# v's and f's results kept in sorted order and gathered by their readers; f's tiles gathered by a token list; one more batch's factors in the first stage

## What was changed

v's and f's sorted result tiles are stored by plain transfers into `sorted_y` as they become complete, and are not scattered back. Their readers gather them by each token's slot, kept in `back`: `token_attention` gathers v's rows, `second_attention` gathers f's rows with an accumulating transfer onto `x`. f's input rows are stored in token order during `token_attention`, f's stage builds a list of the token in each slot (one-hot matrices and 32 small matrix products) and gathers its 16 tiles by it. f's bias rows of seven batches are added in `token_attention`, those of the last batch stay in f's stage. The first stage prepares seven batches' factors rather than six, the last two ahead of its last root, and VectorE does the last batch's two final products.

```diff
                         x_z = core.x[:, z * ST:(z + 1) * ST, :]
-                        do.mark(pool.tensor_tensor(x_z, x_z, b_out[:].unsqueeze(1)
-                                                   .to_broadcast(wide), ALU.add))
+                        biased = pool.tensor_tensor(x_z, x_z, b_out[:].unsqueeze(1)
+                                                    .to_broadcast(wide), ALU.add)
+                        if z < B - 1:
+                            do.mark(biased)
+                        else:
+                            biased.then_inc(last_biased, 1)
+                            for n in range(NEXT - 2, NEXT):
+                                next_factors(n)
                         released(pool, o_sb, z)
                         root(1, o_var, o_rs, z)
+                        if z == B - 1:
+                            return
                         reached(pool, o_sb, z)
                         do(pool.tensor_tensor(out[:], out[:], g_out[:].unsqueeze(1)
                                               .to_broadcast(wide), ALU.mult))
                         pool.tensor_tensor(x_z, x_z, out[:], ALU.add).then_inc(done.s, 1)
                     if ST <= i + 3 < B:
                         factors(i + 3)
-                    if 0 <= i - 4 < NEXT:
+                    if 0 <= i - 4 < NEXT - 2:
...
+                    if z == B - 1:
+                        x_z = core.x[:, z * ST:(z + 1) * ST, :]
+                        reached(dve, o_sb, z)
+                        dve.wait_ge(last_biased, 1)
+                        do(dve.tensor_tensor(out[:], out[:], g_out[:].unsqueeze(1)
+                                             .to_broadcast([P, ST, D]), ALU.mult))
+                        dve.tensor_tensor(x_z, x_z, out[:], ALU.add).then_inc(done.s, 1)
...
 
-NEXT = B - 2
+NEXT = B - 1
...
         self.added = core.lasting_sem("last_biases_added")
 
-    def pool_ahead(self, pool):
-        for t in range(NT):
+    def add(self, pool, b):
+        for t in range(b * ST, (b + 1) * ST):
             pool.indirect_dma_start(
                 self.core.x[:, t, :], None, self.core.dram["group_b2"],
                 bass.IndirectOffsetOnAxis(self.leaf_i[:, t, 3:4], 0),
                 compute_op=ALU.add).then_inc(self.added, 16)
 
+    def pool_ahead(self, pool):
+        self.add(pool, B - 1)
...
+                def gather():
+
+                    pool.iota(column_i[:], pattern=[[1, P]], base=0, channel_multiplier=0
+                              ).then_inc(column_in, 1)
+                    pool.wait_ge(core.rows_out, 16 * B)
+                    pool.wait_ge(token_in, NT)
+                    for t in range(NT):
+                        pool.indirect_dma_start(
+                            xs[t][:, 0:D + 1], None, core.rows_f,
+                            bass.IndirectOffsetOnAxis(token_i[:, 0, t:t + 1], 0)
+                            ).then_inc(tile_in[t], 16)
...
                 if route:
                     route.pool(pool)
-                for f in range(nf):
-                    place(f)
+                    for f in range(nf):
+                        place(f)
+                else:
+                    gather()
                 for f in range(nf):
                     if f + 1 == nf:
                         if route:
                             pool.wait_ge(route.leaves_known, 1)
                         beside.pool_ahead(pool)
-                    pool.drain()
-                    give_back(f)
-                for t in range(NT):
-                    for n, part in enumerate(stored):
-                        pool.wait_ge(part[t], 16 * len(range(n, nf, 2)))
+                    if f + 1 < nf:
+                        pool.drain()
+                        give_back(f)
+                for part in stored:
+                    for t in range(NT):
+                        pool.wait_ge(part[t], 16)
...
                             pair(f + 1, j)
+                if not route:
+                    for t in range(NT):
+                        sp.wait_ge(tile_in[t], 16)
                 beside.sync_ahead(sp)
+                for t in range(NT):
+                    sp.wait_ge(y_sb, no(nf - 1, last_unit(t)) + 1)
+                    sp.dma_start(core.sorted_y[t * P:(t + 1) * P, :],
+                                 ys[(nf - 1) % 2][:, t * D:(t + 1) * D]).then_inc(y_out, 16)
+                sp.wait_ge(y_out, 16 * NT)
...
 
+                def number_tokens():
+
+                    dve.wait_ge(column_in, 1)
+                    do.mark(dve.tensor_copy(column[:], column_i[:]))
+                    do(dve.tensor_scalar(tile_no[:], leaves.token_no[:], leaves.row_no[:, 0:1],
+                                         None, ALU.subtract))
+
+                def locate():
+                    tile, place = tile_row[:, 0], tile_row[:, 1]
+                    do(dve.tensor_scalar(tile, slot[:, 0, :], -HALF_K, 1.0 / P, ALU.add, ALU.mult))
+                    do(dve.tensor_scalar(tile, tile, ROUND, ROUND, ALU.add, ALU.subtract))
+                    do.mark(dve.scalar_tensor_tensor(place, tile, -float(P), slot[:, 0, :],
+                                                     ALU.mult, ALU.add))
+                    do(dve.tensor_tensor(is_tile[:], tile.unsqueeze(2).to_broadcast([P, NT, NT]),
+                                         column[:, 0:NT].unsqueeze(1).to_broadcast([P, NT, NT]),
+                                         ALU.is_equal))
+                    do.mark(dve.tensor_tensor(tile_id[:], is_tile[:],
+                                              tile_no[:].unsqueeze(2).to_broadcast([P, NT, NT]),
+                                              ALU.mult))
+                    do(dve.tensor_scalar(row_id[:], is_tile[:], leaves.row_no[:, 0:1], None,
+                                         ALU.mult))
+                    half = NT // 2
+                    for n in range(2):
+                        q = slice(n * half, (n + 1) * half)
+                        dve.tensor_tensor(is_row[:, q],
+                                          place[:, q].unsqueeze(2).to_broadcast([P, half, P]),
+                                          column[:].unsqueeze(1).to_broadcast([P, half, P]),
+                                          ALU.is_equal).then_inc(numbered, 1)
+                    dve.wait_ge(found_ps, 1)
+                    dve.tensor_copy(token_i[:, 0, :], psZ[:, 0:NT]).then_inc(token_in, NT)
+
                 def token(f, t):
...
                     for k in range(2):
                         starts(0, k)
+                    number_tokens()
+                    for k in range(2):
+                        slots(0, k)
+                    locate()
                     for k in range(2):
                         steps(0, k)
-                    for k in range(2):
-                        slots(0, k)
...
+                def find_tokens():
+                    pe.wait_ge(count_in, 1)
+                    for t in range(NT):
+                        if t % (NT // 2) == 0:
+                            pe.wait_ge(numbered, 1 + t // (NT // 2))
+                        pe.matmul(psZ[:, 0:NT], is_row[:, t, :], tile_id[:, t, :],
+                                  start=(t == 0), stop=False)
+                        last = pe.matmul(psZ[:, 0:NT], is_row[:, t, :], row_id[:, t, :],
+                                         start=False, stop=(t == NT - 1))
+                    last.then_inc(found_ps, 1)
...
-                    for n, f in enumerate("qkv"):
+                    for n in range(2):
                         sp.dma_start(qkv[b % SLOTS4][:, n, :, :],
                                      core.results[n][b * S:(b + 1) * S, :]
                                      .rearrange("(t p) d -> p t d", p=P)).then_inc(qkv_in[b % SLOTS4], 16)
+
+                def store(b):
+                    sp.wait_ge(y_sb, b + 1)
+                    sp.wait_ge(g_sb, b + 1)
+                    sp.dma_start(core.rows_f[b * S:(b + 1) * S, :]
+                                 .rearrange("(t p) d -> p t d", p=P),
+                                 rows[:, b * ST:(b + 1) * ST, 0:D + 1]).then_inc(core.rows_out, 16)
...
+                    if b >= 2:
+                        store(b - 2)
+                for b in range(B - 2, B):
+                    store(b)
 
             @block.gpsimd
             def _(pool):
-                for b in range(biases.AHEAD, B):
+                def gather_values(b):
                     if b >= SLOTS4:
-                        pool.wait_ge(whole, b - SLOTS4 + 1)
-                    biases.gather(pool, b)
+                        pool.wait_ge(o_ps, b - SLOTS4 + 1)
+                    for t in range(ST):
+                        pool.indirect_dma_start(
+                            qkv[b % SLOTS4][:, 2, t, :], None, core.sorted_y,
+                            bass.IndirectOffsetOnAxis(core.back[:, b * ST + t:b * ST + t + 1], 0)
+                            ).then_inc(v_in[b % SLOTS4], 16)
+
```

(91 more changed lines are left out.)

17 lines of the change are left out of this document (9 added, 8 removed).

## The program it belongs to

```python
def _fff(x, nw, nb, w1, b1, w2, b2, act):      # q, k, v, f: one tree each
    node = 0
    for _ in range(8):                          # 255 nodes, 256 leaves
        logit = einsum('bsd,bsd->bs', x, nw[node]) + nb[node]
        node = 2 * node + 1 + (logit > 0)
    leaf = node - 255
    h = act(einsum('bsd,bsdl->bsl', x, w1[leaf]) + b1[leaf])
    return einsum('bsl,bsld->bsd', h, w2[leaf]) + b2[leaf]

xn = (x - mean) / sqrt(std + 1e-5)
q, k, v = _fff(xn, ...), _fff(xn, ...), _fff(xn, ...)     # relu
y = xn + softmax(q @ k.T / 16) @ v
x = x + y + _fff(y, ...)                                  # f, gelu
x = x + cross_attention(layernorm(x), context)
```

## Baseline

| | us |
|---|---|
| median of 3 runs | 1480.68 |
| the profiled execution | 1480.83 |
| its span | 1479.1 |
| TensorE matmul busy | 1218.1 (82%) |
| TensorE weight load busy | 888.6 (60%) |
| VectorE busy | 893.4 (60%) |
| ScalarE busy | 549.1 (37%) |
| GpSimd busy | 456.7 (31%) |
| `t_bias` gather, issue to landing | 5.5 |
| `results_v`, `results_f` scatter, issue to landing | 2.4 |
| `c_found` load of 256 KB, issue to landing | 3.9 |

### Its profile

How to read it: one execution, slowest core, us unless ns; L and a number is a source line. 1 busy time by engine, 2 the same in 40 slices (tenths; PEclk the granted TensorE clock), 3 DMA queues, 4 the chain that set the end, 5 groups by cost and what they waited for, 6 DMA issues and landing times. The chain is left out here.

```text
span 1479.1 us, 24594 instructions
## 1 busy us (share of the span) xinstructions
PE 1218.1 (82%) x7168; PEld 888.6 (60%) x7172; DVE 893.4 (60%) x2560; ACT 549.1 (37%) x1073; POOL 456.7 (31%) x596
## 2 busy tenths in 40 slices
PE   1278799999975788898849459599999869999997
PEld 1176577777764676677638347466666545555554
DVE  7998988998711476675627427445565325444534
ACT  2115465555421225676613246124434331212110
POOL 2237344454454054616365183301100000000000
PEclk9657999999996999999969879779999789999999
DMA  9000000000001724957169063700000000000000
GB/s 276 2 2 1 1 1 1 1 1 2 0 1 22 207 92 130 337 167 260 48 218 320 28 149 84 207 1 1 1 2 2 1 1 1 14 0 14 0 15 15
DMA packets 88198, 97.08 MB, mean 66 GB/s; under 512 B 19657, under 2 KB 72395, under 8 KB 88077
## 3 DMA queue, kind: packets, MB, share of 16 engines
q1 hardware_dynamic: 77324, 70.33, 15.6%
q0 software_dynamic: 10752, 25.27, 5.4%
HBM read 76.60 MB, written 18.96 MB: 65 GB/s over the span
## 5 line engine op out<-in xcount | busy, mean ns | idle before, releaser
L3157 ACT ACTIVATE m_silu<-m_psG 128x512 f32<-128x512 f32 x48 | 28.7, 597 | 215.2 <-PE m_psU L3297 215.2
L3226 DVE TENSOR_TENSOR m_act<-m_silu,m_psU 128x512 f32<-128x512 f32 x48 | 33.0, 688 | 124.7 <-ACT m_silu L3157 109.6
L2737 DVE TENSOR_REDUCE c_max<-c_psA 128x8 f32<-128x2048 f32 x32 | 73.4, 2293 | 56.5 <-PE c_psA L2883 56.5
L2075 PE MATMUL gq_psH<-gq_xT,gq_w 128*128 (+1 forms) x564 | 96.6, 295 | 5.0 <-ACT gq_w L1844 2.5
L2075 PEld LDWEIGHTS gq_psH<-gq_xT,gq_w 128*128 128x128 f32 x564 | 76.0, 195 | 30.2 <-issue 26.7
L3297 PE MATMUL m_psG<-m_xnT,m_gate 128*128 128x512 f32 x192 | 92.3, 604 | 1.2 <-ACT m_xnT L3142 1.2
L2085 PE MATMUL gq_psY<-leaf_w,gq_hT 128*128 (+1 forms) x282 | 87.2, 392 | 4.7 <-DVE gq_hT L1966 4.3
L3297 PE MATMUL m_psU<-m_xnT,m_up 128*128 128x512 f32 x192 | 90.2, 592 | 0.0
L2655 ACT ACTIVATE c_probT<-c_psA 128x2048 f32<-128x2048 f32 x32 | 60.1, 1878 | 61.5 <-PE c_psA L2917 61.5
L755 DVE MATCH_REPLACE8 s_product_a_rest<-a_top,s_product_a_rest 128x256 f32<-128x256 f32 x192 | 76.1, 409 | 0.0
L1966 DVE SCALAR_TENSOR_TENSOR gq_hT<-gq_xT,unit_leaf,gq_act 128x128 f32<-128x128 f32 x141 | 49.7, 353 | 42.9 <-ACT gq_act L1852 34.4
(11 more groups left out here) (515 smaller groups left out, 2965.6 us busy)
## 6 DMA issues: line engine op xcount, KB each, us to landing
leaf_w<-in_group_w SPq DMA_DIRECT2D x128, 128.0 KB, 4.7
leaf_w<-in_group_w SPq DMA_DIRECT2D x64, 256.0 KB, 5.4
gq_x<-sorted_x_v SPq DMA_DIRECT2D x16, 130.0 KB, 4.9
gq_x<-sorted_x_k SPq DMA_DIRECT2D x16, 129.5 KB, 4.4
gq_x<-sorted_x_q SPq DMA_DIRECT2D x16, 129.0 KB, 3.0
gf_x<-sorted_x_f SPq DMA_DIRECT2D x16, 129.0 KB, 3.5
a_w<-in_L_xattn_W SPq DMA_DIRECT2D x2, 1024.0 KB, 13.1
t_qkv<-results_q SPq DMA_DIRECT2D x8, 256.0 KB, 3.5
```

The costliest lines, as they stand in the source:

```text
L2075: last = pe.matmul(psH[n % 2][:, 0:P], w1[n % 3][:, c, :], xT[:, c, bass.ds(g * -P + u * P, P)], start=(c == 0), stop=(c == DC - 1))
L2737: dve.tensor_reduce(out[:, :, :, SUM_ROW], psA[:], AX_X, ALU.max).then_inc(maxes.s, 1)
```

## Expected

Where the change acts, GpSimd's indirect transfers, about 1.26 us each, were taken to set the pace, not arithmetic. Terms -6 -7 +4 -12 -6 sum to -27 us, so 1454 us, between 1442 and 1468.

## Measured

New time over old: 0.9843, so faster.

The changed kernel takes 1458.69 us (median of 4 runs, 1456.73 to 1462.51) where the kernel before takes 1480.61: a ratio of 0.9843, 95% interval 0.9804 to 0.9882, or 21.9 us less. On the chip of the last three experiments the same kernel came to 0.9882 (0.9848 to 0.9916), 17.5 us less.

A forecast was written before the change was run, and what follows sets the result against it.

The forecast's parts named there:

- First stage: End of the first stage: the last two batches' factors fit into GpSimd's 11.8 us idle time; 6 us less.
- End of the q, k, v stage: After v's last sums: plain stores of finished tiles follow the sums closely, instead of scatters; 7 us less.
- Attention: Attention: GpSimd issues 8 transfers a batch instead of 6, then fourteen bias adds of 1.9 us; 4 us more.
- Start of f's stage: Start of f's stage: TensorE's first tile at 852 on the old time scale, not 866.25; net 12 us less.
- The estimate of the list: Start of f's stage: finding the token list costs some 5 us.
- the deduction of some 2 us: f's stage: sixteen gathers at 1.26 us feed TensorE slower than it could go, within the net 12 us less.
- End of f's stage: After f's last sums: plain stores 7 us less, accumulating gathers of 1.9 us each 1 us back; 6 us less.

The follow-up runs named there:

- the last three experiments: On another chip: the changed kernel again, 1463.1 us; it with f's results scattered to token order again, 1464.59 us; it with the first stage's part undone, 1467.15 us.

## Review

### Why the prediction was right in direction and range, and where its terms missed

The prediction said 27 us less, 1454 us, between 1442 and 1468; it came out 21.9 us less, 1458.7. The direction and the range held. Of its five terms two were right, and three were mis-sized, in both directions.

The main cause of the gain is the start of f's stage. GpSimd needs 1.26 us for each of sixteen indirect transfers. Before, all sixteen scatters had to be issued, the last at 861.3, and land before the first sorted tile could be loaded; now each gather brings one tile, and TensorE starts after the first. From the stage's start to TensorE's first tile it took 29.7 us before and takes 13.1 now. With the scatter and the load of sorted tiles put back alone the wait was 29.4 us and the kernel took 0.9977 (0.9948 to 1.0005) of the time before, against 0.9843 and 0.9882 for the changed kernel in two sets of runs: most of the gain.

- First stage, predicted 6 us less: right, for the stretch. GpSimd had waited 11.8 us before the last root, and two batches' factors went into that wait. The stretch from its add of batch 6 to the next stage fell from 30.1 to 23.6 and 24.6 us in two traces. With this part alone undone it was 30.3 us, and the kernel ran at 0.9912 of before against 0.9882 with it, on the same chip; these two are too near to tell apart.
- End of the q, k, v stage, predicted 7 us less: right. From the last sum of v to attention it took 11.4 us and takes 3.4: a plain store of a tile lands in 1.7 us and needs no turn at GpSimd.
- Attention, predicted 4 us more: the step that failed. It is 13.4 us more, 103.8 us from its first work to f's stage where it was 90.3. Two things make it up. (a) 5.9 us: the next stage starts 6.7 us after GpSimd has issued the last of fourteen accumulating bias transfers. The prediction priced their issue (1.9 us each) and named no time behind it. The last one landed by 826.6, 2.7 us after its issue ended; for 4 us more no engine and no transfer is seen at work, and what fills them stays open. With all sixteen adds moved to f's stage, which has room for them, the gap after VectorE's last work fell from 6.9 to 1.2 us. The kernel then took 0.9821 of before, too near 0.9843 to call the time faster. (b) 7.5 us: v's gathers between the bias gathers. The prediction had seen GpSimd's 8 transfers of 1.26 us a batch against a batch period of 8 us, but compared only the last batch's arrival with the old schedule, as if the old slack of the earlier batches were still there and the engines would catch up. GpSimd issued without a pause from the start, 52 gathers in 70.4 us or 1.35 us each, and was through with the last batch's biases 65.2 us after the stage's start, not 60. VectorE waited 7.5 us for biases in two batches. With v scattered again those waits are gone, attention lasts 89.0 us, and the kernel's ratio is 0.9843: the 8 us that v's store saves at one stage's end its gathers spend again in the next.
- Start of f's stage, predicted 12 us less: 16.6 less to the first tile and 16.2 to the last sum. The estimate of the list (5 us) was right at 5.1 us. Half of the miss is the start itself: it was put at 852 on the old time scale, and 13.1 us after the stage's start is 849.7 there. The other half is the deduction of some 2 us for gathers that feed TensorE too slowly: the stage's work after the first tile takes 58.0 us where it took 57.6. The stage's first thirteen units follow each other at 1.43 us in both traces, slower than a transfer each 1.26 us.
- End of f's stage, predicted 7 us less and 1 us back: 7.0 less and 9.5 back. The gathers that accumulate onto the tokens land late: the first statistics stand 10.3 us after the stage's start, 4.0 before. The prediction priced this at 1 us, from an issue of 1.9 us each, where VectorE waited 7.0 us for them to land; and it left out that TensorE, idle for 8.0 us behind that wait, came back at a lower clock. With f scattered to token order again the kernel takes 0.9883 of before, against 0.9882 on the same chip.

TensorE's clock over attention and over the start of the second attention up to its first maximum, changed kernel and then the kernel before (columns: busy us of PE, PEld, DVE, ACT and POOL with instruction counts, granted clock, DMA share, GB/s):

```profile
...
726.90:823.80 96.90, 73.38 (x384) 60.47 (x384) 52.57 (x131) 27.69 (x65) 76.56 (x66) 0.85 0.83 240
...
906.20:929.10 22.90, 14.08 (x52) 10.48 (x52) 6.81 (x17) 2.27 (x5) 10.08 (x13) 0.62 0.84 231
...
```

```profile
...
746.30:835.40 89.10, 67.89 (x384) 56.66 (x384) 51.41 (x115) 26.78 (x65) 42.26 (x36) 0.89 0.68 222
...
935.30:948.80 13.50, 11.11 (x52) 8.36 (x52) 6.94 (x18) 2.28 (x5) 6.40 (x11) 0.85 0.97 278
...
```

The first line of each is attention, the second the start of the second attention: 52 matmuls in both, 14.08 us of TensorE at a granted clock of 0.62 against 11.11 us at 0.85, 3 us more for the same work. It lies in the 36 matmuls behind the wait, 8.63 us at 0.61 (919.6 to 929.1) where before they took 5.45 us at 1.00 (942.4 to 948.8), and is the 3.2 us by which the stretch from the first statistics to the first maximum grew, 12.6 against 9.4. The Trainium skill, "TensorE: Matmul & The Clock Gate", Part 1, says that the engine's idle state is the lower of its two clocks, 1.2 instead of 2.4 GHz; the lower share after the 8.0 us of waiting agrees.

In attention the share of the transfer engines' time in use rose from 0.68 to 0.83. The Trainium skill, "DMA: Bandwidth & Descriptors", Issuing engines are not separate DMA queues, says that transfers run on the same sixteen engines whichever engine issues them. That sharing alone does not lengthen attention: with v scattered again the share was 0.88 and attention lasted 89.0 us, as before. What that kernel lacks is the sixteen gathers of v in GpSimd's row of transfers. TensorE's granted clock, 0.85 where it had been 0.89, was 0.86 with v scattered, so it is not the cause either.

The sum, by the traces: -6.5, -8.0, +13.4, -16.2, -7.0 and +9.5 make -14.8 us on the first chip, and the same stretches make -15.4 on the other, while the measured medians fell by 21.9 and 17.5. The rest is in code that the change does not touch or hardly touches: in the first trace 2.9 us before the add of batch 6, 2.0 in the q, k, v stage, 5.8 in the second attention after its first maximum, and 1.3 the other way in the last stage. Such stretches vary from trace to trace: the first-to-last-maximum stretch was 218.1 to 224.9 us in nine traces, the low values and the high ones both with changed kernels. The first of these is not the change's: in the changed kernel's trace on the other chip the add of batch 6 stands at 442.9, where it stood at 442.8 before. How much of the rest the change brings about was not shown. That the total came out in the range is partly luck. The prediction's 27 was nearer the measured 21.9 than its terms were to theirs: one term 9 us too hopeful and another 8.5, against one 4 us too modest and about 7 us that it had not forecast.

### What to carry to other kernels

Where an engine must issue a row of indirect transfers, let the consumer start after the first: gather tile by tile by an index list, rather than scatter everything and load it back; here that was worth some 16 us, the 5 us for the list already taken off. A plain store in place of a scatter saves the scatter's tail, but the gather has to be issued somewhere: price its issue, its landing and the wait behind it in the stage that reads, and put it where GpSimd has slack. Transfers that only have to be done much later belong in a stage that outlasts them, not at the end of one whose barrier waits for them.

### What the runs showed of the hardware that was not expected

An accumulating indirect transfer of a 128 KB tile keeps GpSimd busy 1.53 to 1.83 us and takes 4.6 us (bias rows) and 5.8 us (f's results) at the median to land, a plain gather of the same size 0.95 and 2.7 us. The landing depends on what else is under way: the same bias adds at the end of attention landed in 3.7 to 3.8 us with f's tiles scattered and loaded, and in 6.9 us at the median with v scattered to token order. The profile by source line (GpSimd's instructions, their durations in ns, then issue to landing), for the bias adds, f's results and the tile gathers:

```profile
...
L1672 POOL DMA_INDIRECT x_tokens<-in_group_b,leaf_rows x16: 1531/1540/1832, 797.8 to 862.9; - x16
...
DMA to landing us min/median/max: 3.8/4.6/7.1
```

```profile
...
L2734 POOL DMA_INDIRECT x_tokens<-sorted_y,sorted_places x16: 1533/1567/1655, 906.6 to 1076.5; - x16
...
DMA to landing us min/median/max: 3.9/5.8/8.0
```

```profile
...
L1812 POOL DMA_INDIRECT gf_x<-rows_f,gf_token_i x16: 949/953/1024, 840.8 to 859.7; - x16
...
DMA to landing us min/median/max: 2.7/2.7/3.1
```

The Trainium skill, "DMA: Bandwidth & Descriptors", Anatomy of one DMA, gives about 2.0 us fixed plus the bytes at 436 GB/s for a transfer issued by GpSimd; for 128 KB that is an estimate of 2.3 us by the page. The plain gather's 2.7 us is near it; the accumulating ones' 4.6 and 5.8 us are twice it and more, and even the quickest, 3.7 us, is above it.

A stage's end waited behind accumulating transfers that nothing in the next stage reads: the next stage's first work came 6.7 us after GpSimd's last issue had ended, in the changed kernel and in the kernel with f's tiles scattered alike. In both, the last 4 us passed after the last transfer had landed.
